# A four-layer graph network on one core: in the third layer, node tile g shares a step with edge tile g - 11 instead of g with g

**Trace summary.** How to read it: one execution, slowest core, us unless ns; L and a number is a source line. 1 busy time by engine, 2 the same in 40 slices (tenths; PEclk the granted TensorE clock), 3 DMA queues, 4 the chain that set the end, 5 groups by cost and what they waited for, 6 DMA issues and landing times. The chain is left out here.

```text
span 3337.2 us, 46258 instructions
## 1 busy us (share of the span) xinstructions
PE 2668.9 (80%) x14325; PEld 1784.8 (53%) x14325; DVE 2612.8 (78%) x3171; ACT 2003.1 (60%) x3400; POOL 1855.0 (56%) x1771
## 2 busy tenths in 40 slices
PE   7899999869999968888886799999999775544342
PEld 3466666546666646566563256666566554322221
DVE  6699999969999969999995269999999996333332
ACT  0177777645666648998994368888888785111111
POOL 4477777333333337777773764554554001777776
PEclk9999999989999989999997999999999997766665
DMA  6366667556666647777772166676666664222221
GB/s 209 111 197 221 221 219 222 182 182 201 197 196 201 201 148 230 235 234 229 233 233 89 58 169 191 186 205 180 192 197 180 175 195 128 74 74 78 78 78 41
DMA packets 474799, 573.34 MB, mean 172 GB/s; under 512 B 65346, under 2 KB 283132, under 8 KB 474430
## 3 DMA queue, kind: packets, MB, share of 16 engines
q1 hardware_dynamic: 412744, 457.19, 44.4%
q0 software_dynamic: 56480, 111.88, 12.0%
q10 hardware_dynamic: 5334, 1.32, 0.2%
HBM read 353.51 MB, written 220.55 MB: 172 GB/s over the span
## 5 line engine op out<-in xcount | busy, mean ns | idle before, releaser
L1292 POOL DMA_INDIRECT g_xd_xs<-table_x,dst_row x196 | 215.1, 1098 | 321.1 <-PE g_psT L1358 226.5
L1804 POOL DMA_INDIRECT f_xs<-table_x,src_row x196 | 189.1, 965 | 312.3 <-POOLq L1216 252.9
L775 POOL DMA_INDIRECT c_xs<-table_x,src_row x196 | 185.0, 944 | 303.0 <-PE c_psT L916 249.8
L765 POOL DMA_INDIRECT c_xs<-table_h,src_row x196 | 219.8, 1121 | 120.6 <-issue 78.5
L1853 PE MATMUL f_psT<-w_ident,f_xs 128*128 128x128 f32 x196 | 53.6, 427 | 285.8 <-DMA f_xs<-table_x,src_row 285.8
L497 POOL DMA_INDIRECT xs<-in_x,src_i x196 | 227.0, 1158 | 85.4 <-issue 55.5
L1867 ACT ACTIVATE f_reluT<-f_psY 128x512 f32<-128x512 f32 x49 | 29.3, 597 | 406.2 <-PE f_psY L1846 406.2
L482 POOL DMA_INDIRECT xd<-in_x,dst_i x196 | 216.8, 1106 | 94.4 <-issue 48.2
L1292 POOL DMA_INDIRECT g_xd_xs<-table_x,src_row x196 | 218.8, 1116 | 59.7 <-issue 59.4
L1913 DVE TENSOR_TENSOR_SCAN f_red<-f_cont,f_red,f_psT 128x512 f32<-128x512 uint8 x48 | 61.4, 1279 | 236.4 <-PE f_psT L1853 236.3
L1811 POOL DMA_INDIRECT out<-f_xo,end_i x196 | 196.1, 1000 | 59.7 <-issue 59.4
(11 more groups left out here) (330 smaller groups left out, 8483.6 us busy)
## 6 DMA issues: line engine op xcount, KB each, us to landing
g_share<-shares SPq DMA_DIRECT2D x196, 192.0 KB
xn<-in_x SPq DMA_DIRECT2D x49, 512.0 KB
table_x<-xo SPq DMA_DIRECT2D x49, 512.0 KB, 2.9
table_x1b<-xb SPq DMA_DIRECT2D x49, 512.0 KB, 4.9
c_xn<-table_x SPq DMA_DIRECT2D x49, 512.0 KB
table_h<-c_xo SPq DMA_DIRECT2D x49, 512.0 KB
c_xn<-table_h SPq DMA_DIRECT2D x49, 512.0 KB
c_x1r<-table_x1b SPq DMA_DIRECT2D x49, 512.0 KB
```

What stands on the lines that cost most here:

```text
L765: pool.indirect_dma_start(out=quarters(rows[:, s, :])[j], out_offset=None, in_=table, in_offset=edge_index(columns, now.n, j)).then_inc(la ...
L775: pool.indirect_dma_start(out=quarters(xs[:, s, :])[j], out_offset=None, in_=table, in_offset=edge_index(h.src_row, now.n, j)).then_inc(sr ...
L1292: pool.indirect_dma_start(out=quarters(xd_xs[:, s, k, :])[j], out_offset=None, in_=table, in_offset=edge_index(columns, now.n, j)).then_in ...
L1804: pool.indirect_dma_start(out=quarters(xs[:, s, :])[j], out_offset=None, in_=table, in_offset=edge_index(h.src_row, now.n, j)).then_inc(sr ...
```

**Timings so far.**

| | us |
|---|---|
| median of 3 runs | 3335.1 |
| the profiled execution, by the clock of the runs | 3338.96 |
| span of the profiled execution | 3337.2 |
| TensorE matmul busy | 2668.9 (80%) |
| VectorE busy | 2612.8 (78%) |
| ScalarE busy | 2003.1 (60%) |
| GpSimd busy | 1855.0 (56%) |

**Reference program.**

```python
loops = jnp.arange(n)
src = concat([edge_index[0], loops]); tgt = concat([edge_index[1], loops])
x_l = (x @ W_l + b_l); x_r = (x @ W_r + b_r); e_emb = ea @ W_e
x_j = x_l[src]
m = leaky_relu(x_j + x_r[tgt] + e_emb, 0.2)
logits = einsum('ehc,hc->eh', m, att)
ex = exp(logits - segment_max(logits, tgt)[tgt])
alpha = ex / (segment_sum(ex, tgt)[tgt] + 1e-16)
out = segment_sum(alpha * x_j, tgt) + bias
h = gelu(out) + x
x3 = layernorm(h) * ln_w + ln_b          # this layer's own norm
x  = layernorm(x + x3)                   # the norm between layers
```

**Change tried.** The epilogue's node part takes tile `g = c`, its edge part still tile `c - 11`. A group of the epilogue now has nodes only in steps 0 to 10, nodes and edges in steps 11 to 48, and edges only afterwards; `parts(g)` says which of the three blocks a shared call covers. Node loads start at once. The number of steps, the order within a step and the computed values stay.

```diff
+        def nodes_in(g):
+            return min(max(g, 0), STEPS)
+        def edges_in(g):
+            return min(max(g - lag, 0), STEPS)
+        def is_group(g):
+            return 0 <= g < STEPS + lag
+        def parts(g):
+            return (0 if is_tile(g) else 2), (3 if is_tile(g - lag) else 2)
...
+            def load_nodes(n):
+                wait(sp, pre2n_ready, n - 3)
+                sp.dma_start(xn[:, n % 4, :, :], node_rows(table, n)).then_inc(node_landed[n % 4], 16)
             load_weights(0)
+            load_nodes(0)
             for c in range(ends):
                 if is_tile(c + 1):
                     load_weights(c + 1)
+                    load_nodes(c + 1)
...
                 if is_tile(e):
-                    wait(sp, pre2n_ready, e - 3)
-                    sp.dma_start(xn[:, e % 4, :, :], node_rows(table, e)).then_inc(node_landed[e % 4], 16)
                     wait(sp, pre2e_ready, e - 3)
...
+                if is_tile(g3):
+                    sp.dma_start(node_rows(io["x3"], g3), x3o[:, 0:2, :]).then_inc(node_stored, 16)
                 if is_tile(e3):
-                    sp.wait_ge(x3_ready, e3 + 1)
-                    sp.dma_start(node_rows(io["x3"], e3), x3o[:, 0:2, :]).then_inc(node_stored, 16)
                     sp.dma_start(edge_rows(io["x3"], e3), by_row(x3o[:, 2, :])).then_inc(edge_stored, 16)
...
-                e0, e1, e2 = c - lag, c - 1 - lag, c - 2 - lag
+                g0, g1, g2 = c, c - 1, c - 2
+                e1, e2 = g1 - lag, g2 - lag
...
-                if is_tile(e1):
-                    pe.wait_ge(gn_ready, e1 + 1)
+                if is_tile(g1):
+                    pe.wait_ge(gn_ready, g1 + 1)
                     for k in range(2):
                         ins = centred(psP[:, k, :], gn[:, k, :])
                     ins.then_inc(en_ready, 1)
+                if is_tile(e1):
                     pe.wait_ge(ge_ready, e1 + 1)
...
-                if is_tile(e1):
+                if is_group(g1):
                     nc.scalar.preload_act_table_set(LN_EXP)
...
-                    nc.scalar.activation(sq1[:, :, :], pre1[:, :, :], ACT.Square).then_inc(sq1_ready, 1)
+                    nc.scalar.activation(sq1[:, a:b, :], pre1[:, a:b, :], ACT.Square).then_inc(sq1_ready, 1)
...
-                if is_tile(e2):
-                    dve.wait_ge(rstd1_ready, e2 + 1)
-                    wait(dve, n1n_turned, e2)
-                    wait(dve, n1e_turned, e2)
-                    scaled(n1[:, :, :], pre1[:, :, :], rstd1[:, :], 3, n1_ready)
+                if is_group(g2):
+                    a, b = parts(g2)
+                    dve.wait_ge(rstd1_ready, g2 + 1)
+                    wait(dve, n1n_turned, nodes_in(g2))
+                    wait(dve, n1e_turned, edges_in(g2))
+                    scaled(n1[:, a:b, :], pre1[:, a:b, :], rstd1[:, 4 * a:4 * b], n1_ready)
```

More of the change, by code:

```diff
@@ L1337, in _ @@
                     sp.dma_start(packed[:, :, :], by_chunk(logits, s)).then_inc(packed_landed, 16)
-                e3 = c - 3 - lag
+                g3, e3 = c - 3, c - 3 - lag
+                if is_group(g3):
+                    sp.wait_ge(x3_ready, g3 + 1)
+                if is_tile(g3):
+                    sp.dma_start(node_rows(io["x3"], g3), x3o[:, 0:2, :]).then_inc(node_stored, 16)
                 if is_tile(e3):
-                    sp.wait_ge(x3_ready, e3 + 1)
-                    sp.dma_start(node_rows(io["x3"], e3), x3o[:, 0:2, :]).then_inc(node_stored, 16)
                     sp.dma_start(edge_rows(io["x3"], e3), by_row(x3o[:, 2, :])).then_inc(edge_stored, 16)
-                    sp.wait_ge(x4_ready, e3 + 1)
-                    sp.wait_ge(x4a_ready, e3 + 1)
-                    sp.dma_start(node_rows(io["out"], e3), x4o[:, :, :]).then_inc(out_stored, 16)
+                if is_tile(g3):
+                    sp.wait_ge(x4_ready, g3 + 1)
+                    sp.wait_ge(x4a_ready, g3 + 1)
+                    sp.dma_start(node_rows(io["out"], g3), x4o[:, :, :]).then_inc(out_stored, 16)
                 s = run_at(c, runs + 2)
@@ L1403, in _ @@
                     nc.tensor.matmul(psA[0:36, 0, :], att_s[:, :], zsl[:, :], start=False, stop=True).then_inc(a_ready, 1)
-                if is_tile(e0):
-                    pe.wait_ge(node_landed[e0 % 4], 16 * (e0 // 4 + 1))
-                    wait(pe, e_kept, min(c + 1, STEPS))
+                if is_tile(g0):
+                    pe.wait_ge(node_landed[g0 % 4], 16 * (g0 // 4 + 1))
+                    wait(pe, e_kept, g0 + 1)
                     for k in range(2):
-                        ins = turned_rows(psT[:, k, :], xn[:, e0 % 4, k, :])
+                        ins = turned_rows(psT[:, k, :], xn[:, g0 % 4, k, :])
                     ins.then_inc(n_turned, 1)
-                if is_tile(e1):
-                    pe.wait_ge(gn_ready, e1 + 1)
+                if is_tile(g1):
+                    pe.wait_ge(gn_ready, g1 + 1)
                     for k in range(2):
@@ L1427, in _ @@
                     rows_of(psA[:, 0, :], [c_here[:, chunk - 1:chunk], d_here[:, chunk - 1:chunk]]).then_inc(d_rows, 1)
-                if is_tile(e2):
-                    pe.wait_ge(n1_ready, e2 + 1)
-                    pe.wait_ge(n_kept, min(e0 + 1, STEPS))
+                if is_group(g2):
+                    pe.wait_ge(n1_ready, g2 + 1)
+                if is_tile(g2):
+                    pe.wait_ge(n_kept, nodes_in(g0 + 1))
                     for k in range(2):
@@ L1433, in _ @@
                     ins.then_inc(n1n_turned, 1)
-                    pe.wait_ge(pre1e_ready, min(e1 + 1, STEPS))
+                if is_tile(e2):
+                    pe.wait_ge(pre1e_ready, edges_in(g1 + 1))
                     turned_rows(psU[:, 0, :], n1[:, 2, :]).then_inc(n1e_turned, 1)
@@ L1452, in _ @@
                                      start=True, stop=True).then_inc(d_cols, 1)
-                if is_tile(e2):
-                    pe.wait_ge(affn_ready, e2 + 1)
-                    pe.wait_ge(pre1n_ready, min(e1 + 1, STEPS))
+                if is_tile(g2):
+                    pe.wait_ge(affn_ready, g2 + 1)
+                    pe.wait_ge(pre1n_ready, nodes_in(g1 + 1))
                     for k in range(2):
@@ L1462, in _ @@
                     pe.wait_ge(e_kept, c + 1)
-                    wait(pe, n_kept, e0 + 1)
-                    wait(pe, affn_ready, e2 + 1)
+                    pe.wait_ge(n_kept, g0 + 1)
+                    wait(pe, affn_ready, g2 + 1)
                     turn_edges(c + 1)
[L1466 to L1469, removed]
+                if is_tile(g0):
+                    pe.wait_ge(n_kept, g0 + 1)
+                    wait(pe, pre1n_ready, g1 + 1)
+                    wait(pe, pre2n_ready, g2 + 1)
                     for k in range(2):
-                        ins = nc.tensor.matmul(psP[:, k, :], h.w["w_l"][:, :], nodeT[:, e0 % 2, k, :],
+                        ins = nc.tensor.matmul(psP[:, k, :], h.w["w_l"][:, :], nodeT[:, g0 % 2, k, :],
                                                start=True, stop=True)
@@ L1487, in _ @@
                 now, last = is_tile(c), is_tile(c - 1)
-                e0, e1, e2, e3 = (c - k - lag for k in range(4))
-                if is_tile(e1):
-                    act.wait_ge(y_ready, e1 + 1)
-                    wait(act, fn_ready, e1 - 1)
+                g0, g1, g2, g3 = (c - k for k in range(4))
+                e1, e2 = g1 - lag, g2 - lag
+                if is_tile(g1):
+                    act.wait_ge(y_ready, g1 + 1)
+                    wait(act, fn_ready, g1 - 1)
                     nc.scalar.activation(gn[:, :, :], psP[:, :, :], ACT.Gelu, bias=h.bl_out[:, :],
@@ L1497, in _ @@
                     nc.scalar.activation(ge[:, :], agg[:, e1 % 2, :], ACT.Gelu, bias=h.col("g_bias")).then_inc(ge_ready, 1)
[L1498 to L1501, removed]
+                if is_tile(g0):
+                    act.wait_ge(n_turned, g0 + 1)
+                    wait(act, y_ready, g0 - 1)
+                    nc.scalar.activation(nodeT[:, g0 % 2, :, :], psT[:, :, :], ACT.Copy).then_inc(n_kept, 1)
                 if now:
@@ L1510, in _ @@
                     nc.scalar.activation(alike[:, (c - 1) % 2, :], psA[0:36, 0, :], ACT.Copy).then_inc(a_kept, 1)
-                if is_tile(e1):
+                if is_group(g1):
                     nc.scalar.preload_act_table_set(LN_EXP)
[L1513 to L1518, removed]
-                                         scale=1.0 / P).then_inc(lnv2_ready, 1)
[L1520 to L1524, removed]
@@ L1525, in _ @@
-                if is_tile(e2):
-                    act.wait_ge(n1n_turned, e2 + 1)
-                    wait(act, en_ready, min(e1 + 1, STEPS))
+                if is_group(g3):
+                    a, b = parts(g3)
+                    first = 0 if a == 0 else 16
+                    act.wait_ge(var2_ready, g3 + 1)
+                    wait(act, rstd2_ready, g3)
+                    if a == 0:
```

(118 more changed lines are left out.)

**After the run.** Run time stayed within half a per cent, up by 0.31%.

| | before | after |
|---|---|---|
| median, us | 3337.22 (12 runs, 3334.17 to 3340.26) | 3347.49 (12 runs, 3345.71 to 3349.88) |
| ratio | | 1.0031, 95% interval 1.0022 to 1.0040 |
| span of the profiled execution, us | 3337.2 | 3345.3 |

The account below looks back on a forecast made before the run. Work is conserved; TensorE would bound the first steps and a VectorE-TensorE-ScalarE chain the tail. +60 us at the start and middle less 85 in the tail gave -25, 3335 to 3310; predicted 3311 us, range 3292 to 3333.

Parts of the forecast that it names:

- the first steps: Steps 0 to 10, now logits and nodes: bound by TensorE, 15.5 us a full step, 170 us in all, +54 us.
- the middle: Steps 11 and 12, once half empty, now carry nodes: +6 us.
- the steady tail step: Tail step with edges alone: a VectorE-TensorE-ScalarE chain, 8.7 us at full clock, 10.3 at granted clock 0.65.
- Twelve steps and a drain of 6 us make 110 to 130: End of the layer, edges alone: 110 to 130 us against 205.5 before, saving 76 to 95 us.
- two partly filled steps and a softmax run: Within the first eleven steps: two partly filled steps, 26 us together, and 4 us for the first softmax run.
- strongest way to slower: Half-clock tail at 12.5 us a step saves only 50; first steps at 17 us cost +75: 3360 us; slower 0.12.

**Why the prediction was wrong.**

The forecast was 3311 us, range 3292 to 3333, and a faster kernel, with a chance of 0.12 for slower; the kernel took 3347.5 and was slower (3337.2 before).

**The main cause of the outcome: the move costs 58 us in the first eleven steps and gives back only 50 in the tail.** The smaller rest is 4 us more in the steps between and 4 less before the next layer starts. The node work went to steps in which TensorE had little room: before, it stood idle for 25.7 of 116.6 us there, and 68 us of its work were added, so the stretch had to grow by at least 43 and grew by 58. The steps it left were bound by VectorE, and 76 us of VectorE work went from them (184 to 108 us busy). But a step with edges alone cannot use the room: it is one serial chain through three engines, 10.0 us of work and 0.8 of hand-over in a step of 10.8, and with TensorE busy only 5.2 us of it the granted clock fell to half, which lengthens the chain.

**Right: the first steps.** The prediction gave a step with logits and nodes 15.5 us, bound by TensorE, and +54 us for the stretch. Measured: 16.0 us and +58. With two more matmuls, 1.7 us of TensorE work, in each of ten such steps the kernel took 17 us more.

**Right: the middle.** Forecast +6 for the partly filled steps 11 and 12; measured +4 from the scan of step 11 to that of step 49.

**Right in kind, a little small in size: the steady tail step.** The prediction had a chain of 8.7 us at full clock and 10.3 at the 0.65 that the drain of the kernel before showed. Measured were 10.8 at a clock of 0.50, and 8.8 with matmuls added that nobody reads, at 1.00. The fault was to carry the range on and add up with its middle (-85 us for the whole tail), though the row of the drain already pointed to the low clock.

**Wrong: "Twelve steps and a drain of 6 us make 110 to 130".** The same stretch took 155 us, so -50 stood where the sum had -85, and this is the term that failed. It priced every tail step as steady. Node tiles also take four stages, so the last of them are still in steps 49 to 51, and in steps 50 and 51 the last softmax run is at work: the three intervals from the scan of step 49 to that of step 52 took 44.9 us (50.8 before), where 26 to 31 had been assumed. That is 14 to 19 us. The seven steady steps add 3 to 15 more (75 us against 61 to 72), and the end of the stretch the rest: the window of the drain alone is 11.0 us and not 6. At full clock, where 110 was forecast, the stretch would still take 141 us (155 less the 15 that the steps after the third gained with the clock kept up), and 19 of the 30 us that are missing lie in those first three intervals. That they are long is measured; how much of it is the last nodes' work and how much the softmax was not separated. The prediction did see this at the other end, where it allowed for two partly filled steps and a softmax run; it left out their counterpart in the tail.

With the clock kept up the change would have been worth something: 3333.2 us, 0.14% under before (interval 0.05 to 0.24%), and the same added matmuls in the kernel before, whose clock in these steps was 0.92 already, made no difference in all. So the half clock costs this tail 14 us, enough to turn a gain of 4 into a loss of 10; it does not explain the rest of the way to the forecast gain of 25.

**Luck in the way to slower.** The prediction's strongest way to slower also had a tail that saves only 50 us at half clock, and the tail saved 50. But it had it from 12.5 us a step throughout, where the steady step took 10.8 and the first three intervals and the end took the rest; and it had +75 for the first steps, where +58 came. The agreement in the 50 is luck.

The Trainium skill, "Perfetto Trace Analysis", section "Optimization Strategy", says that where the most-contended engine changes over time, performance may be improved by interleaving the regimes. Here it did not pay: the receiving steps had 26 us idle on TensorE for the 68 us of work that came, and the steps left behind could not shrink by what VectorE lost.

The Trainium skill, "TensorE: Matmul & The Clock Gate", section "Part 1: The HAM clock gate", states that an idle array drops to 1.2 GHz and a busy one runs at 2.4. The two levels show here: granted clock 0.50 in the edge-only steps, with 2.07 us for a centring, and 1.00 with the added matmuls, with 1.16 us. But the array was not idle at the lower level: it was busy 5.2 of 10.8 us.

**What to carry to other kernels.**

Work that moves from one end of a pipeline to the other is priced twice, by the engine that bounds the step it goes to and by what is left in the step it leaves; there, look for the longest chain through all engines, not for the busiest one. Price the partly filled steps at both ends in the same way. Where the step that is left over uses TensorE little, price its pieces of the chain at half clock too.

**What the runs showed of the hardware.**

- With TensorE busy 5.24 of 10.8 us the granted clock stayed at 0.50; with matmuls added whose results nobody reads, 6.38 busy of 8.8 us, it was 1.00. They made the kernel 14 us faster (3333.2 us against 3347.5).
- Two table loads stand in every tail step, 1.28 us each. The gelu starts 0.02 us after its load has ended. Only the one ahead of the gelu is on the chain; without it the step became 0.6 us shorter, and 1.4 with VectorE's addition moved ahead of the scan as well.
